# The maxima of a duo rounded and split on POOL instead of VectorE

## The chip, the cores and the metric

The kernel runs on one core of a Trainium2 chip. The metric is the time of one execution on the device in microseconds (us). TensorE (PE) multiplies, ScalarE (ACT) takes exponentials and copies out of PSUM, VectorE (DVE) reduces and does elementwise work, POOL (GpSimd) does elementwise work in SBUF, SyncE (SP) issues the transfers.

## The reference, cut to what matters

A decoder of two layers over x (4 x 512 x 128) with a context of 4 x 154 x 128: six blocks, each followed by a layer norm. The change lies in two of them, the causal self-attention and the latent cross-attention of the second layer, with 16 heads of 64:

```python
# _L1_attn_ref: x (4, 512, 128), block-causal by frames of 32
dots = jnp.einsum('bhqd,bhkd->bhqk', q, k) * scale
dots = jnp.where(mask[None, None], dots, -jnp.inf)
attn = jax.nn.softmax(dots, axis=-1)
out = jnp.einsum('bhqk,bhkd->bhqd', attn, v)
# _L1_xattn_ref: queries from x (512), keys from context and x (154 + 512)
dots = jnp.einsum('bhid,bhjd->bhij', q, k) * scale
attn = jax.nn.softmax(dots, axis=-1)
out = jnp.einsum('bhij,bhjd->bhid', attn, v)
```

## The kernel before

The program makes two passes over the batch, each with J = 2 elements. In a pass the stages follow each other: self, cross, light and heavy (the routed block), causal, latent, experts. Causal and latent work in "duos": two heads at a time, 8 duos for an element, so 16 causal and 16 latent duos in a pass, numbered n = 0 to 31, and 64 in the program.

A duo goes through these steps. "duo project" makes queries and keys as a high and a low half. "duo score" multiplies queries by keys on PE (L1304; 3 items in a causal duo, 6 in a latent one), and DVE takes the negated maximum of each row (L1871) into `peaks`, which has two buffers. "duo peaks" (lines 1874 to 1880, on DVE) writes the 128x8 maxima into `peaks_x` as a bf16 value (L1879) and what the rounding left (L1880); a latent duo has its maxima in two halves, of which it first takes the minimum (L1877). "duo crest" turns `peaks_x` by matmuls on PE (L1316), and ACT copies the result (L1520). "duo dots" makes the scores again in transposed order (L1329), adds the crest to them (L1334), and ACT takes the exponential (L1529). "duo sum" multiplies by the values on PE (L1353), while POOL adds the exponentials up item by item (L2185, L2186 and L2188 in a causal duo; L2190, L2192 three times and L2195 in a latent one). "den" sums those totals on PE (L1367), "settle" takes the reciprocal on DVE (L1886) and multiplies on POOL (L2201). "end a" and "end b" project the output of an element, then come its normalisations (L1735; the root of the variance is a power on POOL, L2140).

The order of all these steps is written out by a planner: each step of duo n has a due time in windows of 12 units (`across_put`), the list is sorted by it, and every engine walks the one list and runs its own part of a step, in order. "duo peaks" of n is due at 11.9 of window n. In window n + 1 "duo crest" of n is due at 1.4, the dots from 2.8 (causal) or 2.4 (latent), the additions on POOL 3.6 or 2.3 after their dots; settle of n is due at 2.82 or 2.42 of window n + 2. So when "duo peaks" of n is due, the additions of duo n - 1 stand around it: in a causal window two come before and the third after it, in a latent window those of items 1 to 4 before and that of item 5 after it.

`link` and `step` put a semaphore on an instruction and make its own engine wait for it, where the next reads what it wrote. PE's score and dot banks go round in a ring of three pairs of PSUM banks.

Of the kernel before, what the change touches and what calls it, by code (L numbers as in the profile page):

```python
# [135 lines left out]
def decoder(nc, i, out):  # L136
# [6 lines left out]
    def sem(name):  # L143
        return ctx.enter_context(nc.semaphore(name))

    with ctx:
        self_, cross = narrow_shapes()
        light, heavy = shapes()
        causal, latent = wide_shapes()
# [41 lines left out]
        peaks = sb("peaks", [P, 2, 4, T])  # L191
        peaks_x = sb("peaks_x", [P, T, 4, 32], BF16)
# [99 lines left out]
        exp_done, recip_ready = Count(sem("exp_done")), Count(sem("recip_ready"))  # L292
        probs_ready = Count(sem("probs_ready"))
        duo_projected, duo_high, duo_halved = sem("duo_projected"), sem("duo_high"), sem("duo_halved")
        duo_scored, duo_peaked, duo_split = sem("duo_scored"), sem("duo_peaked"), sem("duo_split")
        duo_dotted, duo_exp = sem("duo_dotted"), sem("duo_exp")
        duo_summed, duo_taken = sem("duo_summed"), sem("duo_taken")
# [365 lines left out]
        def duo_scores_done(n, k):  # L663
            return sum(len(duos[m][0].score_packs) for m in range(n)) + k + 1
# [118 lines left out]
        with nc.Fori(0, B // J) as turn_:  # L783
            with nc.Block() as block:
# [921 lines left out]
                def _(dve):  # L1706
                    def link(ins):

                        ins.then_inc(dve_step.sem, 1)
                        dve.wait_ge(dve_step.sem, dve_step.next("dve"))  # L1710
# [154 lines left out]
                    def duo_score(st, n, item):  # L1865
                        at = 2 * (ring2["duo score", st.name, n, item] % RING)
                        dve.wait_ge(duo_scored, duo_scores_done(n, item))
                        for r, t, tiles, c0, w in st.peaks[item]:
                            dst = peaks[:, n % 2, r:r + 2, t:t + tiles]
                            src = psum[:, at:at + 2, c0:c0 + tiles * w].rearrange("p h (t c) -> p h t c", t=tiles)  # L1870
                            ins = dve.tensor_reduce(dst, src, AXX, ALU.max, negate=True)  # L1871
                        ins.then_inc(duo_peaked, 1)

                    def duo_peaks(st, n):
                        dve.wait_ge(duo_peaked, duo_scores_done(n, len(st.score_packs) - 1))
                        if st is latent:
                            link(dve.tensor_tensor(peaks[:, n % 2, 0:2, :], peaks[:, n % 2, 0:2, :], peaks[:, n % 2, 2:4, :], ALU.min))  # L1877
                        m = peaks[:, n % 2, 0:2, :].rearrange("p r t -> p t r")
                        link(dve.tensor_copy(peaks_x[:, :, 0:4:2, 0], m))  # L1879
                        dve.tensor_tensor(peaks_x[:, :, 0:4:2, 1], m, peaks_x[:, :, 0:4:2, 0], ALU.subtract).then_inc(duo_split, 1)  # L1880

                    def settle(n):
                        if n >= 2:
# [183 lines left out]
                    for what, st, *k in order:  # L2067
                        if what == "score":
                            maximum(st, *k)
                        elif what == "reciprocal":  # L2070
                            reciprocal(st, *k)
                        elif what == "turn":
                            turn(st, *k)
                        elif what == "weigh":
                            weigh(st, *k)
                        elif what == "prep":
                            narrow(st, *k)
                        elif what == "quad score":
                            quad_score(st, *k)
                        elif what == "peaks":  # L2080
                            split_peaks(st, *k)
                        elif what == "untangle":
                            untangle(st, *k)
                        elif what == "norm":
                            norm(st, *k)
                        elif what == "norm2":
                            norm2(st, *k)
                        elif what == "context":
                            variance([(c_tok[k[0]][0:n, m, :], n) for m, (k0, n) in enumerate(CT)])
                        elif what == "context2":  # L2090
                            context2(*k)
                        elif what == "route":
                            route_scores(*k)
                        elif what == "zero":
                            zero(*k)
                        elif what == "value":
                            value(st, *k)
                        elif what == "project":
                            project(st, *k)
                        elif what == "duo project":  # L2100
                            duo_project(st, *k)
                        elif what == "duo score":
                            duo_score(st, *k)
                        elif what == "duo peaks":
                            duo_peaks(st, *k)
                        elif what == "settle":
                            settle(*k)
                        elif what == "end b":
                            end_b(st, *k)
                        elif what == "descent":  # L2110
                            descent_start()
                        elif what == "descend":
                            descent(*k)
                        elif what == "descended":
                            descended()
                        elif what == "columns":
                            columns()
                        elif what == "pick":
                            pick(*k)
                        elif what == "end0":  # L2120
                            end0(*k)
                        elif what == "end":
                            end(st, *k)
                        elif what == "end2":
                            end2(st, *k)
                        elif what == "expert logits":
                            expert_logits(*k)
                        elif what == "expert weights":
                            expert_weights(*k)
# [5 lines left out]
                def _(pool):  # L2135
# [36 lines left out]

                    step.n = 0

                    def add_up(st, n, item):

                        if item == 0:
                            return
                        pool.wait_ge(duo_exp, duo_dots_done(n, item))
                        e, t = dense[n % 2], total[n % 2]  # L2180
                        if item == 1 and n >= 2:
                            pool.wait_ge(misc.ready, misc.at["den", n - 2])
                        if st is causal:
                            if item == 1:
                                step(pool.tensor_tensor(t[:, :, P:S], e[:, :, P:S], e[:, :, S:2 * S - P], ALU.add))  # L2185
                                step(pool.tensor_tensor(t[:, :, 3 * P:S], t[:, :, 3 * P:S], e[:, :, 2 * S - P:2 * S], ALU.add))  # L2186
                            else:
                                pool.tensor_tensor(t[:, :, 2 * P:S], t[:, :, 2 * P:S], e[:, :, 2 * S:2 * S + 2 * P], ALU.add).then_inc(totals_ready, 1)  # L2188
                        elif item == 1:
                            step(pool.tensor_tensor(t[:, :, :], e[:, :, 0:S], e[:, :, S:2 * S], ALU.add))  # L2190
                        elif item < 5:
                            step(pool.tensor_tensor(t[:, :, :], t[:, :, :], e[:, :, item * S:(item + 1) * S], ALU.add))  # L2192
                        else:
                            own = slice(0, C - P)
                            pool.tensor_tensor(t[own, :, :], t[own, :, :], e[own, :, item * S:(item + 1) * S], ALU.add).then_inc(totals_ready, 1)  # L2195
# [19 lines left out]
                    for what, st, *k in order:  # L2215
                        if what == "reciprocal":
                            normalise(st, *k)
                        elif what == "dots" and st is self_:
                            cut(*k)
                        elif what == "quad score" and st is cross and k[1] == 0:  # L2220
                            rest_keys(k[0])
                        elif what == "duo sum":
                            add_up(st, *k)
                        elif what == "settle":
                            settle(*k)
                        elif what in ("end", "norm", "context", "end b"):
                            root()
# [49 lines left out]
```

## Time and profile before

| | us |
|---|---|
| median of 3 runs | 2298.23 |
| lowest and highest run | 2295.77, 2312.85 |
| profiled execution | 2305.46 |
| its span | 2303.9 |
| causal and latent stages, first pass | about 440 to 1045 |
| causal and latent stages, second pass | about 1577 to 2190 |

All times of the rows are of the one profiled execution, from the start of its span. A matmul group is shown with the number of instructions merged into it; what stands in brackets is how long the engine had been idle before it and what ended the idle time. Ends of matmuls are modelled, and durations on POOL are rough.

### The profile page before, as it was taken

To read this page: it belongs to the slowest core of one execution; us is meant where nothing else is said; L and a number is where in the kernel's file an instruction comes from. 1 tells how busy PE (TensorE), PEld (TensorE's weight loads), DVE (VectorE), ACT (ScalarE), POOL (GpSimd) and SP (SyncE) were. 2 spreads that over 40 slices of the span, in tenths; PEclk is the share of its full clock that TensorE was granted. 3 is DMA by queue.
4 is the path that set the end of the run, shared out by engine and by line. 5 is a ranking of instruction groups with operands and counts; after the bars stand their busy time and mean duration, and the time that the engine had idled before them with its cause. 6 is when DMAs were issued, how large, how long until landed. Compare 5 with 4: busy or idle time off the path is not lost. (4 is left out here: it accounts for less than half of the span.)

```text
span 2303.9 us, 32872 instructions
## 1 busy us (share of the span) xinstructions
PE 1997.6 (87%) x12772; PEld 849.2 (37%) x12772; DVE 1406.1 (61%) x2801; ACT 885.9 (38%) x1492; POOL 806.8 (35%) x842
## 2 busy tenths in 40 slices
PE   7998767799898999898969877678999989989798
PEld 2223345444332333224623324454433323323255
DVE  5545594476776666654446547745676776766444
ACT  2544444243433443342225544342433334434321
POOL 2321231143344554661013203212333455635600
PEclk6869879899999999998979998799999999999899
DMA  3000000100001000000030000001000010000000
GB/s 109 1 1 1 1 1 1 44 1 1 1 1 55 1 1 1 1 1 0 5 115 1 1 1 1 1 1 44 1 1 1 1 55 1 1 1 1 1 1 10
DMA packets 24399, 27.02 MB, mean 12 GB/s; under 512 B 2885, under 2 KB 20398, under 8 KB 23726
## 3 DMA queue, kind: packets, MB, share of 16 engines
q1 hardware_dynamic: 24238, 24.83, 3.5%
q8 instruction: 106, 1.74, 0.3%
q14 instruction: 55, 0.45, 0.1%
HBM read 23.77 MB, written 1.05 MB: 11 GB/s over the span
## 5 line engine op out<-in xcount | busy, mean ns | idle before, releaser
L1871 DVE TENSOR_REDUCE peaks<-psum 128x2 f32<-128x1024 f32 (+3 forms) x320 | 308.0, 972 | 233.4 <-PE psum L1304 151.4
L1529 ACT ACTIVATE arena<-psum 128x1024 f32<-128x1024 f32 (+2 forms) x288 | 280.9, 975 | 290.9 <-PE psum L1334 290.9
L1353 PE MATMUL psum<-arena,v_arena 128*64 128x512 f32 (+4 forms) x1280 | 303.0, 561 | 0.4
L1886 DVE RECIPROCAL hx<-psum 128x512 f32<-128x512 f32 x64 | 214.9, 3358 | 104.8 <-PE psum L1367 104.8
L1329 PE MATMUL psum<-qk 64*128 64x512 f16 (+4 forms) x1920 | 235.5, 352 | 30.4 <-DVE qk L1863 10.4
L2192 POOL TENSOR_TENSOR arena<-arena 128x1024 f32<-128x1024 f32 x96 | 225.6, 2350 | 69.2 <-ACT arena L1529 65.2
L2201 POOL TENSOR_TENSOR o_arena<-o_arena,hx 128x512 f32<-128x512 f32 x64 | 81.1, 1267 | 473.6 <-DVE hx L1886 473.6
L1818 DVE TENSOR_REDUCE peaks<-psum 128x4 f32<-128x616 f32 (+2 forms) x160 | 150.4, 947 | 121.2 <-PE psum L982 56.0
L1304 PE MATMUL psum<-qk 64*128 64x512 f16 (+4 forms) x2304 | 213.5, 306 | 10.8 <-DVE qk L1863 7.9
L2166 POOL TENSOR_SCALAR arena<-arena,rden 128x128 f32<-128x128 f32 (+1 forms) x160 | 84.0, 526 | 307.7 <-DVE rden L1912 307.5
L2140 POOL TENSOR_TENSOR rstd<-ve,neg_half 128x4 f32<-128x4 f32 x40 | 40.6, 1016 | 384.9 <-DVE ve L1729 378.1
L1304 PEld LDWEIGHTS psum<-qk 64*128 64x128 f16 x2304 | 83.2, 95 | 165.4 <-issue 106.5
L1329 PEld LDWEIGHTS psum<-qk 64*128 64x128 f16 (+1 forms) x1920 | 70.3, 94 | 183.2 <-issue 71.9
L2150 POOL TENSOR_SCALAR_AFFINE_SELECT arena<-arena 128x256 f32<-128x256 f32 x192 | 72.8, 407 | 174.5 <-ACT arena L1587 174.0
L1621 ACT ACTIVATE arena<-psum,negmax 128x128 f32<-128x128 f32 (+1 forms) x160 | 61.9, 388 | 158.7 <-DVE negmax L1899 158.3
L1242 PE MATMUL psum<-x_t,w_b 128*128 128x512 f32 x256 | 115.9, 594 | 3.0 <-DVE arena L2052 3.0
L1353 PEld LDWEIGHTS psum<-arena,v_arena 128*64 128x64 f32 (+1 forms) x1280 | 67.1, 136 | 116.4 <-issue 105.5
L1587 ACT ACTIVATE arena<-psum 128x768 f32<-128x768 f32 (+1 forms) x96 | 82.7, 881 | 43.8 <-PE psum L1012 43.2
L1506 ACT ACTIVATE qk<-psum 128x512 f16<-128x512 f32 x64 | 38.2, 597 | 151.6 <-PE psum L1282 151.6
L1652 ACT ACTIVATE arena<-psum 128x512 f32<-128x512 f32 x72 | 43.0, 597 | 135.0 <-PE psum L1242 129.7
L1103 PE MATMUL psum<-qk 128*128 128x128 f32 (+1 forms) x320 | 81.9, 356 | 14.9 <-ACT arena L1621 12.6
L1899 DVE TENSOR_REDUCE negmax<-psum 128x1 f32<-128x128 f32 (+1 forms) x160 | 50.4, 315 | 67.2 <-PE psum L1103 62.8
(301 smaller groups left out, 3492.8 us busy)
## 6 DMA issues: line engine op xcount, KB each, us to landing
w_b<-in_w_e SPq DMA_DIRECT2D x4, 1024.0 KB, 7.0
w_b<-in_w_qkv SPq DMA_DIRECT2D x2, 1536.0 KB, 9.6
w_a<-in_w_kv SPq DMA_DIRECT2D x2, 1024.0 KB, 5.7
x_t<-in_x_t SPq DMA_DIRECT2D x4, 256.0 KB, 3.0
x<-in_x SPq DMA_DIRECT2D x4, 256.0 KB
w_a<-in_w_kvl SPq DMA_DIRECT2D x2, 512.0 KB, 4.7
w_b<-in_w_o SPq DMA_DIRECT2D x2, 512.0 KB, 10.5
w_a<-in_w_ql SPq DMA_DIRECT2D x2, 512.0 KB, 3.5
```

Of the source, the lines that this page charges most:

```text
L1103: mm = pe.matmul(s[:, 0:w], q[:, t * P:(t + 1) * P], keys[:, k0:k0 + w], start=True, stop=True)
L1242: pe.matmul(bk[:, :], w[:, c * P:(c + 1) * P], x_t[j][:, :], start=True, stop=True).then_inc(ln.ready, 1)
L1304: mm = pe.matmul(banks[h][:, c0:c0 + k1 - k0], q[own, a, t * P:(t + 1) * P], keys[own, b, k0:k1], start=(e == 0 and (a, b) == (0, 0)), sto ...
L1329: pe.matmul(banks[h][0:k1 - k * P, c0:c0 + q1 - q0], keys[own, a, k * P:k1], q[own, b, q0:q1], start=(e == 0 and (a, b) == (0, 0)), stop=T ...
L1353: mm = pe.matmul(sums_bank[64 * h:64 * h + 64, q0:q1], v_wide[0:rows_, k, P * p + 64 * h:P * p + 64 * h + 64], dense[n % 2][0:rows_, h, at ...
L1529: act.activation(dense[n % 2][0:rows_, :, c0:c1], psum[0:rows_, at:at + 2, 0:c1 - c0], ACT.Exp).then_inc(duo_exp, 1)
L1587: act.activation(dst, src, ACT.Exp).then_inc(dots_exp, 1)
L1818: dve.tensor_reduce(dst, src, AXX, ALU.max, negate=True).then_inc(quad_peaked, 1)
L1871: ins = dve.tensor_reduce(dst, src, AXX, ALU.max, negate=True)
L1886: dve.reciprocal(share[n % 2], bk[:, :]).then_inc(misc.free, 1)
L2166: pool.tensor_scalar(pr, pr, rden[:, ug % 2, t:t + 1], 1.0, ALU.mult, ALU.mult).then_inc(probs_ready.sem, 1)
L2192: step(pool.tensor_tensor(t[:, :, :], t[:, :, :], e[:, :, item * S:(item + 1) * S], ALU.add))
```

## The change

The copy and the subtraction of "duo peaks" go from DVE to POOL, for causal and latent duos, at the same place of the list. The minimum of a latent duo stays on DVE and signals POOL by a new semaphore. For causal duos DVE does nothing at this step. DVE's first reduction of a duo now waits until the maxima of two duos before have been split, as it writes the same buffer of `peaks`. No transfer is touched.

```diff
--- before.py
+++ after.py
@@ -292,6 +292,7 @@
         exp_done, recip_ready = Count(sem("exp_done")), Count(sem("recip_ready"))
         probs_ready = Count(sem("probs_ready"))
         duo_projected, duo_high, duo_halved = sem("duo_projected"), sem("duo_high"), sem("duo_halved")
+        duo_least = sem("duo_least")
         duo_scored, duo_peaked, duo_split = sem("duo_scored"), sem("duo_peaked"), sem("duo_split")
         duo_dotted, duo_exp = sem("duo_dotted"), sem("duo_exp")
         duo_summed, duo_taken = sem("duo_summed"), sem("duo_taken")
@@ -1865,6 +1866,8 @@
                     def duo_score(st, n, item):
                         at = 2 * (ring2["duo score", st.name, n, item] % RING)
                         dve.wait_ge(duo_scored, duo_scores_done(n, item))
+                        if item == 0 and n >= 2:
+                            dve.wait_ge(duo_split, n - 1)
                         for r, t, tiles, c0, w in st.peaks[item]:
                             dst = peaks[:, n % 2, r:r + 2, t:t + tiles]
                             src = psum[:, at:at + 2, c0:c0 + tiles * w].rearrange("p h (t c) -> p h t c", t=tiles)
@@ -1872,12 +1875,9 @@
                         ins.then_inc(duo_peaked, 1)
 
                     def duo_peaks(st, n):
+
                         dve.wait_ge(duo_peaked, duo_scores_done(n, len(st.score_packs) - 1))
-                        if st is latent:
-                            link(dve.tensor_tensor(peaks[:, n % 2, 0:2, :], peaks[:, n % 2, 0:2, :], peaks[:, n % 2, 2:4, :], ALU.min))
-                        m = peaks[:, n % 2, 0:2, :].rearrange("p r t -> p t r")
-                        link(dve.tensor_copy(peaks_x[:, :, 0:4:2, 0], m))
-                        dve.tensor_tensor(peaks_x[:, :, 0:4:2, 1], m, peaks_x[:, :, 0:4:2, 0], ALU.subtract).then_inc(duo_split, 1)
+                        dve.tensor_tensor(peaks[:, n % 2, 0:2, :], peaks[:, n % 2, 0:2, :], peaks[:, n % 2, 2:4, :], ALU.min).then_inc(duo_least, 1)
 
                     def settle(n):
                         if n >= 2:
@@ -2101,7 +2101,7 @@
                             duo_project(st, *k)
                         elif what == "duo score":
                             duo_score(st, *k)
-                        elif what == "duo peaks":
+                        elif what == "duo peaks" and st is latent:
                             duo_peaks(st, *k)
                         elif what == "settle":
                             settle(*k)
@@ -2172,6 +2172,16 @@
 
                     step.n = 0
 
+                    def duo_peaks(st, n):
+
+                        pool.wait_ge(duo_peaked, duo_scores_done(n, len(st.score_packs) - 1))
+                        if st is latent:
+                            pool.wait_ge(duo_least, n - first_duo["latent", 0] + 1)
+                        q = st.nq
+                        m = peaks[:, n % 2, 0:2, 0:q].rearrange("p r t -> p t r")
+                        step(pool.tensor_copy(peaks_x[:, 0:q, 0:4:2, 0], m))
+                        pool.tensor_tensor(peaks_x[:, 0:q, 0:4:2, 1], m, peaks_x[:, 0:q, 0:4:2, 0], ALU.subtract).then_inc(duo_split, 1)
+
                     def add_up(st, n, item):
 
                         if item == 0:
@@ -2221,6 +2231,8 @@
                             rest_keys(k[0])
                         elif what == "duo sum":
                             add_up(st, *k)
+                        elif what == "duo peaks":
+                            duo_peaks(st, *k)
                         elif what == "settle":
                             settle(*k)
                         elif what in ("end", "norm", "context", "end b"):
```

## Rows read from the trace of the kernel before

**Rows 1.** The page, part 1: busy us (share) xinstructions of each engine.

```profile
PE 1997.6 (87%) x12772; PEld 849.2 (37%) x12772; DVE 1406.1 (61%) x2801; ACT 885.9 (38%) x1492; POOL 806.8 (35%) x842
```

**Rows 2.** Who waited for whom, whole span: us in total, times, longest us.

```profile
PE psum L1316 <- DVE peaks_x L1880: 23.6, 28, 1.3
```

**Rows 3.** Timeline of PE, first pass: start us, us, engine, line, operation, [idle <-releaser].

```profile
583.18 0.40 PE L1316 MATMUL psum<-ident_bf,peaks_x 128*128 128x128 bf16 x4 [1.25 <-DVE peaks_x L1880]
...
595.22 0.55 PE L1329 MATMUL psum<-qk 64*128 64x256 f16 x6 [3.97 <-DVE qk L1863]
...
722.83 0.40 PE L1316 MATMUL psum<-ident_bf,peaks_x 128*128 128x128 bf16 x4 [0.88 <-DVE peaks_x L1880]
...
913.21 0.40 PE L1316 MATMUL psum<-ident_bf,peaks_x 128*128 128x128 bf16 x4 [0.30 <-DVE peaks_x L1880]
...
1001.83 0.40 PE L1316 MATMUL psum<-ident_bf,peaks_x 128*128 128x128 bf16 x4 [0.90 <-DVE peaks_x L1880]
...
1019.49 0.40 PE L1316 MATMUL psum<-ident_bf,peaks_x 128*128 128x128 bf16 x4 [1.26 <-DVE peaks_x L1880]
```

**Rows 4.** Timeline of DVE in one latent window of the first pass.

```profile
812.38 0.80 DVE L1871 TENSOR_REDUCE peaks<-psum 128x4 f32<-128x616 f32 x1 [3.71 <-PE psum L1304]
813.22 1.19 DVE L1877 TENSOR_TENSOR peaks<-peaks 128x8 f32<-128x8 f32 x1
...
814.66 2.24 DVE L1880 TENSOR_TENSOR peaks_x<-peaks,peaks_x 128x8 bf16<-128x8 f32 x1
```

**Rows 5.** Timeline of POOL in the same window.

```profile
812.03 2.35 POOL L2192 TENSOR_TENSOR arena<-arena 128x1024 f32<-128x1024 f32 x1 [2.17 <-ACT arena L1529]
814.50 2.34 POOL L2195 TENSOR_TENSOR arena<-arena 26x1024 f32<-26x1024 f32 x1
```

**Rows 6.** Tile peaks: instructions, ns min/median/max, first and last start us, forms.

```profile
L1879 DVE CAST peaks_x<-peaks x64: 184/186/1274, 453.3 to 2156.9; 128x8 bf16<-128x8 f32 x64
L1880 DVE TENSOR_TENSOR peaks_x<-peaks,peaks_x x64: 195/198/2243, 453.5 to 2157.2; 128x8 bf16<-128x8 f32 x64
...
L1877 DVE TENSOR_TENSOR peaks<-peaks x32: 166/1210/1247, 665.1 to 2155.9; 128x8 f32<-128x8 f32 x32
```

**Rows 7.** Timeline of PE in the same latent window.

```profile
815.00 1.07 PE L1353 MATMUL psum<-arena,v_arena 26*64 26x512 f32 x4
816.96 0.40 PE L1316 MATMUL psum<-ident_bf,peaks_x 128*128 128x128 bf16 x4 [0.89 <-DVE peaks_x L1880]
...
819.01 1.08 PE L1367 MATMUL psum<-arena,ones_f 128*64 128x512 f32 x4
```

**Rows 8.** Timeline of POOL in the cross-attention stage, four copies as one row.

```profile
142.25 0.98 POOL L2159 COPY qk<-o_arena 32x26 f16<-32x26 f16 x4
```

**Rows 9.** Groups by line and form: xcount | busy us, mean ns.

```profile
L2190 POOL TENSOR_TENSOR arena<-arena 128x1024 f32<-128x1024 f32 x32 | 75.4, 2357 | 0.0
...
L1880 DVE TENSOR_TENSOR peaks_x<-peaks,peaks_x 128x8 bf16<-128x8 f32 x64 | 70.0, 1094 | 2.2
...
L2140 POOL TENSOR_TENSOR rstd<-ve,neg_half 128x4 f32<-128x4 f32 x40 | 40.6, 1016 | 384.9 <-DVE ve L1729 378.1 <-DVE ve L1743 6.4
...
L2186 POOL TENSOR_TENSOR arena<-arena 128x256 f32<-128x256 f32 x32 | 23.8, 742 | 2.5
```

**Rows 10.** Timeline of POOL in a steady causal window.

```profile
546.23 1.27 POOL L2188 TENSOR_TENSOR arena<-arena 128x512 f32<-128x512 f32 x1
```

**Rows 11.** Timeline of PE in the same causal window.

```profile
546.59 0.40 PE L1316 MATMUL psum<-ident_bf,peaks_x 128*128 128x128 bf16 x4
```

**Rows 12.** Timeline of POOL at the last duo of the first pass.

```profile
1012.18 7.20 POOL L2192 TENSOR_TENSOR arena<-arena 128x1024 f32<-128x1024 f32 x3
```

**Rows 13.** Waits of PE in the first pass from 440 to 1045 us.

```profile
PE psum L1367 <- POOL arena L2195: 5.3, 2, 5.0
...
PE psum L1329 <- DVE qk L1859: 4.8, 2, 4.4
...
PE psum L1279 <- DVE qk L1863: 4.4, 1, 4.4
```

## The prediction

> **What bounds the kernel now.** I read the page's busy shares first, then who waited for whom, then the timelines of four engines in one latent window and one causal window. TensorE (PE) is busy for 87% of the span [rows 1], so an edit pays only where PE stands idle. One list of such places belongs to this change: PE's crest matmul (L1316) waited 28 times for VectorE's subtraction L1880, 23.6 us in all [rows 2]. A pass is half of the program and each pass has the same 14 of these waits. Nine of the 14 are latent windows in which PE stands for 0.88 to 0.92 us, some 8.1 us a pass (the first and the last of the nine in [rows 3]). Another latent window has 0.30, the last duo of the pass has 1.26, and one causal window 1.25 [rows 3]; the first duo of each stage has the rest.
>
> Why VectorE (DVE) is late is seen in one latent window. Its last reduction ends at 813.18 (812.38 + 0.80). Then come three instructions on 128x8 elements: the minimum takes 1.19 us and ends at 814.41, a copy follows, and the subtraction runs from 814.66 to 816.90 [rows 4]. At the same time POOL adds totals from 812.03 to 814.38 and from 814.50 to 816.84 [rows 5]. Both long instructions of DVE end within 0.1 us of the end of an addition on POOL. They are small: the shortest of the 32 minima took 166 ns and the shortest of the 64 subtractions 195 ns, the longest 1247 and 2243 [rows 6]. So in this stage DVE doesn't work for those 3.4 us, it stands behind POOL's additions. PE has finished its previous matmul at 816.07 (815.00 + 1.07) and starts the crest at 816.96 [rows 7].
>
> **The change, part by part.** *Removed from DVE:* the copy and the subtraction of all 64 duos. In the latent stage the blocked subtraction goes away; the minimum stays on DVE and stays blocked by the addition that runs when it comes.
>
> *Added to POOL:* a copy and a subtraction of 128x8, with a wait between. The trace has no such pair on POOL, so I bound it. Four copies of 32x26 with a wait after each took 0.98 us [rows 8], 0.245 each with the wait. Additions took 742 ns for 256 elements and 2357 for 1024 [rows 9]: 2.10 ns an element, which leaves about 0.20 us at no elements and 0.22 at eight. So the pair is 0.245 + 0.22, near 0.47; with the way in, I take 0.5. The lower end is 0.4, if the second costs no more than a copy without its wait. The upper end is the only small two-input instruction of POOL in the trace, the power of 128x4 at 1016 ns [rows 9]: 2.1 for the pair if both cost that. A power is more work than a copy or a subtraction, and the copies row shows that POOL's small instructions can be short, so I stay at 0.5.
>
> *Its place in POOL's queue, latent.* The planner's times put the step behind the addition of item 4 and ahead of that of item 5. In the window shown, item 4 ends at 814.38 and the minimum at 814.41, so POOL can start near 814.5 and is done near 815.0; PE comes to the crest at 816.07 and finds it ready with 1.0 us to spare. The 0.89 goes, in each of the nine, and so does the 0.30: a gain of 8.4 us a pass. Behind the step, item 5's addition starts about 0.6 later and ends near 817.45 instead of 816.84; PE's matmul of the totals (L1367) stood at 819.01 [rows 7] and comes at 818.1, so it still finds it done, with 0.7 to spare.
>
> *Its place, causal.* Here POOL's queue is settle, two additions (L2185, L2186), the step, the third addition (L2188). In the steady windows POOL came free for L2188 at 546.23 [rows 10]; the step now takes that place and ends near 546.73. PE started its crest at 546.59 without having waited [rows 11], so it waits for about 0.2. The delay is not made up, because the next settle hangs on PE's totals and DVE's reciprocal behind this crest: each such window pays again. There are 4 of these windows a pass; in the others PE has value matmuls or output projections between, or POOL is not yet that late. Cost: 0.8 a pass.
>
> *One causal window gains.* The wait of 1.25 [rows 3] comes because DVE's four normalisations stand ahead of the copy in its queue; POOL has none there. But the next long wait, 3.97 for DVE's L1863 [rows 3], starts from DVE's own chain, which becomes shorter by only the two instructions that leave it, 0.4, and what it had idled. I take 0.6 of the 1.25; the ends are 0.4 and 1.25.
>
> *Where POOL makes it later.* In the first duo of either stage nothing blocks DVE, and its 0.19 + 0.20 [rows 6] becomes 0.5 and a hop: 0.15 lost, twice a pass. In the last duo the additions of items 2 to 4 run as one block until 1019.38 [rows 12]; DVE's subtraction slipped in right at its end and PE started at 1019.49 [rows 3]. POOL's step begins only then: crest and item 5 come 0.55 later. This is the one place where the totals are PE's wait already (L1367 for POOL's L2195, 5.3 us in 2 [rows 13]), so the 0.55 goes through to the end of the pass.
>
> *The wait added on DVE* (the reduction of item 0 waits for the split of two duos before) is met a whole window earlier; it costs nothing, and one reduction of delay if that were wrong.
>
> Sum for a pass: -8.4 - 0.6 + 0.8 + 0.3 + 0.55 = -7.35 us, for two passes -14.7. From the profiled execution's own 2305.46 that is 2290.8. That execution lies 7.2 above the median of 2298.23, within what the three runs spread (2295.77 to 2312.85); taken off the median the sum gives 2283.5, and I say 2283, 0.6% less. Over 1% either way (under 2275.2, over 2321.2) is about what a measurement of this kernel can tell from no change.
>
> **Rivals.** *POOL is the slower engine for it, mildly.* DVE needs 0.39 for the pair when nothing blocks it [rows 6]; if POOL took twice that, 0.8, each tight causal window would lose 0.5, the last duo 0.85 and the two first ones 0.45 each: -8.4 - 0.6 + 2.0 + 0.85 + 0.9 = -5.25, or -10.5: 2288. Against it speak the fixed part of 0.20 in [rows 9] and the copies. The Trainium skill, GPSIMD Engine Reference, section Engine selection, advises VectorE for elementwise work and puts GpSimd at about half its speed on two inputs; by that the time would be this 2288.
>
> *Slower: the small pair is dear on POOL.* If both cost what the power costs, 2.1, the step in the latent window ends near 816.6: 0.55 of each 0.89 comes back, and item 5 ends near 819.05, by when PE wants the totals at 818.7, so the gain is gone. The four tight causal windows lose 1.8 each, of the other twelve I let five lose two thirds of that, the last duo loses 2.15, the two first ones 1.75 each: 7.2 + 6 + 2.15 + 3.5 = 19 a pass, less 0.6: 37 in all, 2335. The mechanism decides at a pair of about 1.3 us, where causal losses reach the latent gain. For it speaks only the power row; against it the copies at 0.245.
>
> *Nothing is won.* The two engines share a path, as [rows 4, 5] show: work that leaves one for the other could stand in the same queue, with the crest freed and the totals late instead. It takes 0.7 more delay at item 5 than I count before PE waits at L1367, and 1.6 more before all of the 0.89 has turned into that wait: 2298. The Trainium skill, Perfetto Trace Analysis, section Optimizing Scalar/DVE Operations, warns that moving work between these two might not help, because they share a port; by that it is this 2298.
>
> *More is won.* DVE is rid of about 2.4 us a latent window [rows 4, 6], and PE has other long waits for DVE: 4.8 us at L1329 for L1859, 4.4 at L1279 for L1863 [rows 13], 3.97 in the causal window. These come where DVE's normalisations and router run against POOL's additions. If 6 of these 13 us went too in each pass, 12 more in all: 2271. Against it: those chains begin at a reciprocal that waits for PE, and the blocking there stays.
>
> **How the numbers follow.** Forecast 0.60; POOL mildly slower 0.13; nothing won 0.11; more won 0.10; slower 0.06. The predicted time is that of the first, 2283. Of the cases' weight the fourth, and 0.02 of the first, lie beyond -1%: faster 0.12. The last, and 0.01 of the third, lie beyond +1%: slower 0.07. Same: 0.81. The range goes down to the case of more won and up past nothing won, with the spread of a median: 2270 to 2303, leaving out the slow case and the outer half of the fast one.
>
> **What would show it.** Right: L1316's wait on the latent windows is gone, and where it is left its releaser is POOL; the minimum still takes some 1.2 us; a pair of about 0.5 on POOL; the distance of crests falls by 0.9 in steady latent windows and rises by about 0.2 in steady causal ones; DVE's busy time falls by the 70 us of the subtraction [rows 9] and the copy's share, and the span follows only where PE had stood. Wrong: the small instructions on POOL at 0.5 us or more, a wait of PE for L2195 in every latent window, or the long waits for L1859 and L1863 grown or shrunk by microseconds, which would mean that the order in which DVE and POOL meet has shifted.

## The result and the profile after

The changed kernel takes 2293.97 us (median of 20 runs, 2270.63 to 2301.82) against 2309.73 for the kernel before, measured again with 20 runs (2287.25 to 2326.06). The ratio, of means, is 0.9927, with a 95% interval of 0.9899 to 0.9956: 16.7 us or 0.7% less. The forecast of 14.7 us less lies inside the interval (10.2 to 23.3 us). Executions over 1.5% above the fastest of their kernel count as slow and are left out of all ratios; the traces of two runs below (nothing moved, POOL waits; and three duos on DVE) are of slow ones, and their steady windows are the same as in the traces of fast ones.

Whole spans of single executions are no measure for 10 us here: the first crest of the program comes between 429 and 454 us in the profiles of this study, though all these kernels do the same up to there. So the traces are compared by the distances between crests (starts of the crest matmul), which repeat to 0.02 us where the clock is the same. A window is the distance from one crest to the next, and is named by the crest that it leads to.

| first pass, us | before | after |
|---|---|---|
| first to last crest | 565.70 | 559.52 |
| of it causal (crests 0 to 15) | 197.78 | 197.30 |
| of it latent (crests 15 to 31) | 367.92 | 362.22 |
| steady latent window | 20.26 | 19.46 |
| steady causal window | 11.18 | 11.24 to 11.36 |
| window into crest 10, into crest 11 | 15.24, 16.64 | 13.93, 17.29 |
| window into the last crest | 17.66 | 18.37 |
| second pass, first to last crest | 568.95 | 556.85 |

With the wait of the first crest (0.16 longer) the first pass is 6.0 us shorter, and the second 11.9. The two passes run the same work, so this difference needs a reason. It lies in five windows, into crests 11, 19, 24, 26 and 27, in which TensorE's granted clock was not at the full level throughout (0.80 to 0.94 in at least one of the four passes; in all other windows 0.99 or 1.00). These five win 0.2 us in the first pass and 6.1 in the second. The other 26 win 5.9 and 6.0.

In the changed kernel the lines of PE and DVE are some numbers further on: the crest matmul is L1317, the totals L1368, the minimum L1880, the split on POOL L2182 and L2183, item 5's addition L2205. The first fence is part 1 of the page after, to be read against [rows 1]:

```profile
PE 2005.8 (87%) x12772; PEld 851.7 (37%) x12772; DVE 1317.0 (57%) x2673; ACT 884.2 (39%) x1492; POOL 831.1 (36%) x970
```

DVE is 89 us less busy, POOL 24 us more. Next, the waits of PE in the first pass from 440 to 1045 us (total, times, longest), against [rows 13]:

```profile
PE psum L1368 <- POOL arena L2205: 5.6, 2, 5.3
PE psum L1330 <- DVE qk L1864: 5.2, 2, 4.0
...
PE psum L1330 <- DVE qk L1860: 4.8, 2, 4.4
...
PE psum L1280 <- DVE qk L1864: 4.2, 1, 4.2
...
PE psum L1317 <- POOL peaks_x L2183: 3.1, 3, 1.8
```

The crest's 14 waits of 11.8 us have become three of 3.1: the two first duos of the stages and the last duo. The long waits for DVE stand as they were.

One latent window after, DVE, then POOL, then PE, against [rows 4], [rows 5] and [rows 7]:

```profile
799.98 1.19 DVE L1880 TENSOR_TENSOR peaks<-peaks 128x8 f32<-128x8 f32 x1
801.88 1.23 DVE L1874 TENSOR_REDUCE peaks<-psum 128x2 f32<-128x1024 f32 x1 [0.70 <-POOL peaks_x L2183]
```

```profile
798.80 2.35 POOL L2202 TENSOR_TENSOR arena<-arena 128x1024 f32<-128x1024 f32 x1 [2.17 <-ACT arena L1530]
801.33 0.22 POOL L2182 CAST peaks_x<-peaks 128x8 bf16<-128x8 f32 x1 [0.18 <-DVE peaks L1880]
801.63 0.24 POOL L2183 TENSOR_TENSOR peaks_x<-peaks,peaks_x 128x8 bf16<-128x8 f32 x1
801.80 2.33 POOL L2205 TENSOR_TENSOR arena<-arena 26x1024 f32<-26x1024 f32 x1
```

```profile
801.76 1.07 PE L1354 MATMUL psum<-arena,v_arena 26*64 26x512 f32 x4
802.77 0.40 PE L1317 MATMUL psum<-ident_bf,peaks_x 128*128 128x128 bf16 x4
...
804.99 1.08 PE L1368 MATMUL psum<-arena,ones_f 128*64 128x512 f32 x4
```

The minimum is held up as before (1.19, until POOL's addition ends at 801.15). POOL's pair runs from 801.33 to 801.87. PE comes to the crest at 802.77 and doesn't wait; item 5's addition ends at 804.13, 0.86 before PE wants the totals.

### The profile page after: what moved, and what is told of

Its sections match the earlier page's. It is cut to its first block and busy times, and to the rows that moved or that the text cites. A ratio compares the mean times of both kernels' runs of the same rounds, so it can differ in the third digit from the quotient of the medians.

```text
span 2292.6 us, 32928 instructions
## 1 busy us (share of the span) xinstructions
PE 2005.8 (87%) x12772; PEld 851.7 (37%) x12772; DVE 1317.0 (57%) x2673; ACT 884.2 (39%) x1492; POOL 831.1 (36%) x970
## 3 DMA queue, kind: packets, MB, share of 16 engines
q8 instruction: 106, 1.74, 0.3%
```

## The experiments

Each edit is against the changed kernel, but for the two marked as against the kernel before. The distance and its two parts are those of the first pass, and the distance of the second stands behind them; the ratio is to the kernel before, with its 95% interval. The kernel before has 565.70 and 568.95.

| run | first to last crest, us | causal | latent | second pass | ratio |
|---|---|---|---|---|---|
| the change | 559.52 | 197.30 | 362.22 | 556.85 | 0.9927 (0.9899 to 0.9956) |
| latent duos only on POOL | 560.03 | 197.77 | 362.26 | 560.04 | 0.9962 (0.9929 to 0.9995) |
| causal duos only on POOL | 568.57 | 196.65 | 371.92 | 565.49 | 1.001 (0.998 to 1.004) |
| nothing moved, POOL waits | 559.13 | 197.77 | 361.36 | 559.25 | 0.9942 (0.9894 to 0.999) |
| scrap work on DVE | 560.97 | 198.68 | 362.29 | 560.26 | 0.9945 (0.9912 to 0.9977) |
| POOL's pair three times | 575.04 | 207.53 | 367.51 | 575.01 | 1.0135 (1.0084 to 1.0186) |
| crest ahead of the sums | 555.55 | 196.72 | 358.83 | 555.57 | 0.9916 (0.9884 to 0.9948) |
| and three duos on DVE | 555.16 | 197.13 | 358.03 | 556.27 | 0.985 (0.9774 to 0.9926) |
| POOL waits for the norms | 549.74 | 193.18 | 356.56 | 549.72 | 0.9855 (0.982 to 0.9891) |
| nothing moved, all waits | 548.45 | 194.20 | 354.25 | 548.41 | 0.9809 (0.9765 to 0.9853) |
| all on the change | 545.38 | 193.56 | 351.82 | 545.29 | 0.981 (0.9766 to 0.9853) |

**One stage at a time.** The split is chosen by stage on both engines; the second run has `causal` in its place.

```diff
+        def on_pool(st):
+            return st is latent
...
-                        elif what == "duo peaks":
+                        elif what == "duo peaks" and on_pool(st):
```

> Only the latent duos are split on POOL; causal duos are split on VectorE as before. Measure: the distance from the first to the last crest (PE L1316 or its counterpart) of the first pass, 565.7 us in the kernel before (197.8 causal, 367.9 latent) and 559.5 in the changed one (197.3 and 362.2). Theory (the gain is the end of the blocked subtraction in latent windows, the causal part is worth under 1 us): causal 197.8, latent 362.2, together 560.0, steady latent windows 19.46 instead of 20.26; ratio to the kernel before 0.993. Rival (VectorE being lighter is what pays, wherever): the causal part brings its share, so about half of the gain is gone, 563.

> Only the causal duos are split on POOL; latent duos are split on VectorE as before. Theory: causal 197.3, latent 367.9, together 565.2 against 565.7 before; the one causal window with normalisations ahead of the split gets 1.3 us shorter and the next one 0.65 longer; ratio 1.000 within what can be measured. Rival (VectorE being lighter pays): about half of the 6.2 us, 562.5, ratio 0.996.

The latent half alone gives 362.26 in its latent part, the same as the change, and 19.45 in steady windows; causal stays at 197.77. Its ratio alone, 0.9962, would allow half of the gain as well as all of it; it is the distances of both passes, 560.03 and 560.04, that put the rival's 563 out.

The causal half alone can't be told from the kernel before by its ratio. Its windows into crests 10 and 11 are 13.92 and 16.67: the first is 1.3 shorter, as expected, but the second is not 0.65 longer. Its latent part is 4 us longer than before, which wasn't expected: 3.2 of it lie in the windows into crests 24 and 26, each 1.6 longer. The first of them begins with matmuls at the low level of TensorE's clock (granted clock 0.53 for 3.6 us; six L1333 in 1.42 us there, 0.82 elsewhere), 1.1 us behind a crest's wait of 0.91 of the kind that steady windows have too. This comes without the edit too: the second pass of the kernel before has the same two windows as long (21.79 and 29.20, at a granted clock of 0.92 and 0.94), and the second pass of this run has not (20.25 and 27.56). So the gain is in the main in the latent windows, and the causal part is worth 0.5 to 1.2 us a pass; that much of the theory stands.

**The same gain with nothing moved** (against the kernel before). POOL holds back item 5 until DVE has split the next duo:

```diff
                         else:
+                            if n + 1 < len(duos):
+                                pool.wait_ge(duo_split, n + 2)
                             own = slice(0, C - P)
```

> The kernel before, all splitting on VectorE, with one wait added on POOL: the last addition of a latent duo (item 5) starts only when the maxima of the next duo have been split. Nothing is moved. Theory (what cost was that POOL's addition of item 5 began before VectorE's subtraction and held it up): the subtraction falls from 2.2 us to 0.2, the crest no longer waits, steady latent windows 19.46, the first latent and the last duo keep their time of before; first to last crest 559.0, ratio 0.992 to 0.993, as good as the change or a little better. Rival (what pays is that VectorE has fewer instructions): no gain, 565.7, ratio 1.000. Rival (POOL's additions are themselves on the path): slower than before by the delay of 0.5 us a window, 573.

The same window: DVE, POOL and PE of this run.

```profile
808.71 1.18 DVE L1877 TENSOR_TENSOR peaks<-peaks 128x8 f32<-128x8 f32 x1
809.93 0.19 DVE L1879 CAST peaks_x<-peaks 128x8 bf16<-128x8 f32 x1
810.15 0.20 DVE L1880 TENSOR_TENSOR peaks_x<-peaks,peaks_x 128x8 bf16<-128x8 f32 x1
```

```profile
810.52 2.34 POOL L2197 TENSOR_TENSOR arena<-arena 26x1024 f32<-26x1024 f32 x1 [0.65 <-DVE peaks_x L1880]
```

```profile
811.50 0.40 PE L1316 MATMUL psum<-ident_bf,peaks_x 128*128 128x128 bf16 x4
```

The subtraction that took 2.24 us in [rows 4] takes 0.20, the crest has no wait, the steady windows are 19.46, and the distance is 559.13 (559.25 in the second pass). The last window, 17.84, is 0.18 longer than before, which wasn't expected. So the gain is not that DVE is lighter, nor that POOL does the work: it is that a long addition on POOL no longer begins between DVE's two small instructions. By the ratio this run and the change can't be told apart.

**DVE's work put back, off the path** (cut; `scrap` is a part of the tile `o_den` that nobody reads).

```diff
+                        m = peaks[:, n % 2, 0:2, :].rearrange("p r t -> p t r")
+                        link(dve.tensor_copy(scrap[:, :, 0:4:2, 0], m))
+                        link(dve.tensor_tensor(scrap[:, :, 0:4:2, 1], m, scrap[:, :, 0:4:2, 0], ALU.subtract))
```

> The changed kernel, and VectorE still does a copy and a subtraction of the same size for each duo, into a place that nobody reads. The crest hangs on POOL's split alone, VectorE has all its instructions back. Theory (only the way to the crest matters, VectorE's time as such is hidden): first to last crest 559.5 to 560.5, steady latent windows 19.5, ratio 0.993 to 0.994; the scrap subtraction is again blocked for 2 us or so by POOL's additions. Rival (VectorE being lighter pays): the gain goes, 565, ratio 0.999.

The latent part is 362.29: unchanged. The causal part is 1.38 longer, 0.89 of it in the window into crest 11, whose wait for DVE's L1865 grows to 5.0; so the distance, 560.97, lies above the 560.5 expected at most. One half of the expectation failed: the scrap subtraction was mostly not held up, because POOL was at its own small pair then, as the row of that tile shows (ns min/median/max):

```profile
L1886 DVE TENSOR_TENSOR o_den<-peaks,o_den x64: 194/196/2208, 429.1 to 2131.5; 128x8 bf16<-128x8 f32 x64
```

So this run gave back DVE's instructions, but not its blocked time. That blocked time alone, off the path, would cost nothing was not tried.

**How dear POOL's step may be.**

```diff
+                        for _ in range(2):
+                            step(pool.tensor_copy(peaks_x[:, 0:q, 0:4:2, 0], m))
+                            step(pool.tensor_tensor(peaks_x[:, 0:q, 0:4:2, 1], m, peaks_x[:, 0:q, 0:4:2, 0], ALU.subtract))
                         step(pool.tensor_copy(peaks_x[:, 0:q, 0:4:2, 0], m))
```

> The changed kernel with POOL's copy and subtraction done three times over, so that the step takes about 1.8 us instead of 0.54. Theory (POOL's step is free only up to the 0.9 us by which it is ahead of PE in a latent window, and in a steady causal window it lies on the loop crest, totals, reciprocal, settle, additions, crest): steady latent windows 19.85 instead of 19.46, steady causal windows 12.5 instead of 11.24, the last duo 1.2 later; first to last crest 569 (566 to 572), slower than the kernel before (565.7) by a few us a pass, ratio 1.00 to 1.01. Rival (the place in POOL's queue doesn't matter, only that VectorE is free): 559.5, ratio 0.993.

The first and the last of POOL's rows of a step, and PE's two waits in the first pass:

```profile
834.52 0.22 POOL L2183 CAST peaks_x<-peaks 128x8 bf16<-128x8 f32 x1 [0.19 <-DVE peaks L1880]
...
836.02 0.24 POOL L2186 TENSOR_TENSOR peaks_x<-peaks,peaks_x 128x8 bf16<-128x8 f32 x1
```

```profile
PE psum L1317 <- POOL peaks_x L2186: 19.4, 22, 3.0
PE psum L1368 <- POOL arena L2208: 7.7, 10, 5.6
```

The step takes 1.74 us. Steady causal windows are 12.44, as expected; steady latent ones 20.00, a little above 19.85. The distance is 575.04 and not 569: the loop through POOL holds in more causal windows than I had counted (seven between 12.37 and 12.68), and the causal part alone is 10.2 longer. 2.2 of that is the window into crest 1, 12.22 instead of 10.06, which begins behind a wait of 1.94 and has a granted clock of 0.86. The rival, that POOL's place is free, is out. From 0.54 to 1.74 us the distance rises by 15.5, or 13 us for each us of the step; on that line it meets the 565.7 of before at a step of 1.0 us (0.54 + 6.18 / 13). This is a rough estimate, a straight line through two points.

**What took back a tenth.** Due time of the sums' copy, so that ScalarE (ACT) copies the crest first in latent duos:

```diff
-            across_put(n, last + 0.4, "take duo", st, n)
+            across_put(n, last + (0.8 if st is latent and n + 2 < len(duos) else 0.4), "take duo", st, n)
```

> The changed kernel with one due time moved: in latent duos ScalarE copies the crest before it copies the sums of the duo before (take duo due 0.4 later). Theory (the 0.8 that a steady latent window won instead of 0.9 is short by what the crest's copy stands behind the copy of the sums): steady latent windows 19.30 to 19.35 instead of 19.46, first to last crest 558, ratio 0.992. Rival (the dots wait for something else): 19.46 and 559.5.

ACT in a steady window of the change, where the crest's copy (L1521) follows that of the sums (L1535) without a gap, and then of this run:

```profile
822.34 0.60 ACT L1535 ACTIVATE o_arena<-psum 128x512 f32<-128x512 f32 x1 [1.76 <-PE psum L1354]
822.84 0.59 ACT L1521 ACTIVATE ho<-psum 128x512 bf16<-128x512 f32 x1
```

```profile
824.27 0.60 ACT L1521 ACTIVATE ho<-psum 128x512 bf16<-128x512 f32 x1 [2.08 <-PE psum L1317]
824.76 0.59 ACT L1535 ACTIVATE o_arena<-psum 128x512 f32<-128x512 f32 x1
```

The steady window is 19.29. With the wait for POOL gone, the dots had waited 0.17 for ACT. That is some 1.6 us of the drop to 555.55, where 558 was expected. The rest lies mostly in the window into crest 19 (granted clock 0.93, for 0.87 in the first pass of the change) and that into crest 11 (0.90 for 0.80). Against the second pass of the change, where these two windows had the same clock as here, the drop is 1.3.

**Three duos back on DVE**, on top of that:

```diff
+        def on_pool(st, n):
+            return n not in (0, 16, 31)
```

> As the run with the crest ahead of the sums, and duos 0, 16 and 31 of a pass are split on VectorE, all others on POOL. Theory (in these three nothing or too little held VectorE up, so POOL's step is only longer): the window into duo 16 is 14.2 instead of 14.47, the last one 17.7 instead of 18.37; first to last crest 557.2, ratio 0.991. Rival (the last duo is bound by POOL's additions whoever splits): 558.

The windows into crests 16 and 31 are 14.22 and 17.67, as before the change, where the run above has 14.47 and 18.23. The 0.8 is won, and the causal part is 0.4 longer in this run, because the window into crest 10 is 14.30 instead of 13.93. In it DVE's reciprocal (L1897) starts 0.37 later behind the matmuls of the totals than in the run above; why was not settled. The ratio of 0.985 rests on two executions, and the traces show no such gain over the run above.

**The other long waits are of the same kind.** POOL starts no addition until DVE has normalised the latent stage's input:

```diff
                         elif what == "settle":
                             settle(*k)
+                        elif what == "norm2" and st is latent:
+                            pool.wait_ge(tokens_ready, tokens_at("latent", "norm", *k))
```

> The changed kernel with a wait on POOL behind the root of the latent stage's input norms: it starts no further addition until VectorE has done the four normalisations. Nothing else is moved. Theory (VectorE's other long stalls are of the kind that the change removed: small instructions held up by POOL's additions, and here too it is enough that POOL lets them go first): PE's wait of 4.0 for L1864 in the causal part and that of 4.2 in the latent part fall under 1 us, the low clock behind them goes too, windows 11 and 19 get shorter by 4 to 6 us each; first to last crest 549 (546 to 552), ratio 0.983 (0.980 to 0.987). Rival (POOL's additions come too late for it): windows 11 and 19 keep their length or the totals wait, 559 or more.

DVE's four normalisations in the window into crest 19, first of the change, then of this run, with POOL's next addition:

```profile
718.47 5.42 DVE L1736 TENSOR_SCALAR xs<-x,mv,rstd 128x128 f32<-128x128 f32 x4
```

```profile
716.52 1.20 DVE L1736 TENSOR_SCALAR xs<-x,mv,rstd 128x128 f32<-128x128 f32 x4
```

```profile
717.80 2.36 POOL L2200 TENSOR_TENSOR arena<-arena 128x1024 f32<-128x1024 f32 x1 [0.93 <-DVE xs L1736]
```

POOL starts its addition 0.9 us later, and the normalisations take 1.20 instead of 5.42. The window into crest 11 falls from 17.29 to 13.17 and that into crest 19 from 26.45 to 19.48. PE's wait of 4.2 is gone; that of 4.0 in the window into crest 11 is still 1.9, not under 1 as expected. Both windows win more than their waits did, because the low clock behind the waits goes too: the granted clock rises from 0.80 and 0.87 to 1.00 in both. The distance is 549.74, 9.8 less than the change in the first pass and 7.1 less in the second.

**A version that beats both, in two ways.** The first (against the kernel before) moves nothing: it has the wait ahead of item 5, that for the normalisations, and the crest's copy ahead of the sums'. The second is the change with the three duos on DVE, the wait for the normalisations and the crest's copy ahead.

```diff
+                                pool.wait_ge(duo_split, n + 2)
...
+                            pool.wait_ge(tokens_ready, tokens_at("latent", "norm", *k))
...
+            across_put(n, last + (0.8 if st is latent and n + 2 < len(duos) else 0.4), "take duo", st, n)
```

> The kernel before with nothing moved from VectorE: POOL waits ahead of item 5 for the next duo's split and behind the latent norms' root for the normalisations, and ScalarE copies the crest ahead of the sums in latent duos. Theory (the order in which the two engines meet is all of the gain): steady latent windows 19.3, windows 11 and 19 at 13 and 19.5, first to last crest 546 to 549, ratio 0.984. Rival (a part of the gain needs the work to be on POOL): 2 to 4 us a pass longer than the run that has the split on POOL as well.

> The changed kernel with all that paid: duos 0, 16 and 31 split on VectorE, the crest copied ahead of the sums, POOL waiting for the latent normalisations. Theory: the gains lie in different windows and add: steady latent windows 19.3, windows 11 and 19 at 13 and 19.5, last window 17.7; first to last crest 545 to 547, ratio 0.983 (0.979 to 0.987). Rival (what one wins another gives back): 549, as with the wait for the normalisations alone.

Both have 19.29 in steady latent windows, 17.7 in the last one, and 13.1 and 19.3 into crests 11 and 19. Their ratios are the same, 0.9809 and 0.981, and neither interval reaches that of the change. By the traces the second is 3.07 us a pass shorter, which is the rival's size; but 1.66 of that is the window into crest 26 (28.75 and 27.09), and 0.81 the one into crest 27 (28.02 and 27.21). There the granted clock differs (0.94 and 1.00, then 0.88 and 0.94), in both passes. Where the splitting is done doesn't decide it: the run with the wait for the norms alone splits on POOL and has 28.74 and 27.90, at 0.94 and 0.88. What brings the low clock there was not settled. The other 0.6 lies in the causal part, where the window into crest 10 is 15.24 and 14.30. So the order of the two engines is nearly all of the gain, and that POOL does the splitting may be worth a little or nothing.

## Why the prediction was right, and where a step missed

- *The nine latent waits and the 0.30*: predicted 8.4 a pass. All ten are gone. In the first pass the nine windows became 7.35 shorter together and not 8.1, and the tenth, into crest 26, 0.47. ACT's order took 0.1 to 0.17 from most of them, and gave 0.16 to the windows into crests 21 and 25, which had had no wait. I had followed the crest on PE and POOL and left out who copies it next.
- *What the clock took*: nothing was counted. The windows into crests 11, 19 and 27 hold a wait of about 4 us or more, after which PE runs at its low level for a time, and that time differs between executions of the same work. In the first pass it was longer after the change: the window into crest 19 won only 0.46, and that into crest 27 lost 0.83. In the second pass the window into crest 19 won 1.74 (granted clock 0.87 before, 0.93 after), and that into crest 27 lost 0.06. Over the six runs that have the wait and the latent crest freed, the window into crest 19 was between 24.97 and 26.45 in the first pass. The windows into crests 24 and 26 won 2.33 and 2.11 in the second pass, as the kernel before had a stretch at the low level there (granted clock 0.92 and 0.94). In the window into crest 24 such a stretch came in two of the four passes that have the crest's wait of 0.9 ahead of it, and in none of the 18 that have no such wait; that the change does away with it is not shown.
- *POOL's pair*: estimated 0.47 to 0.5, measured 0.54 (0.219 + 0.24 and a gap of 0.08). The bound of 2.1 was far off: against DVE's 0.39 the pair is 1.4 times as long. By the Trainium skill, GPSIMD Engine Reference, section Engine selection, two-input elementwise work takes about twice as long on GpSimd; here the two-input one took 0.24 against 0.20, so the measurement decides for this size.
- *The steady causal windows*: predicted 0.2 in each of four and not made up, 0.8 a pass. Measured 0.12, 0.05, 0.18 and 0.05; of the sum of 0.40 the next windows with slack took back 0.21 (0.11 and 0.10). So this step failed: the delay is neither 0.2 in each nor permanent. The loop itself is there, as the run with three pairs shows (12.44 in each).
- *The causal window that gains*: predicted 0.6 net, with the next window taking back the rest. The window into crest 10 became 1.31 shorter in both passes. The next was 0.65 longer in the first, where its granted clock was 0.80 for 0.90 before, and 0.03 shorter in the second, at 0.90 in both. So 0.66 in the first pass is near the forecast by chance: at the same clock nothing was taken back, and the term was half of what it should be.
- *First duos and last duo*: predicted 0.15, 0.15 and 0.55; measured 0.16, 0.25 and 0.71, where the run with these duos on DVE gives the last two back. One reading was wrong: in the last duo of the kernel before the subtraction didn't slip in behind POOL's block, it began at 1017.23 and took 2.20, held up until the block's end.
- *Sum*: predicted 7.35 a pass, 14.7 in all; measured 6.0 in the first pass and 11.9 in the second by the crests, and 16.7 (10.2 to 23.3) by the runs. The 26 windows at the full clock win 5.9 and 6.0, where the terms that fall into them come to 6.05: ACT's order and the first and last duos took more than was counted, the causal windows cost less, and the misses nearly cancel. In the five windows with the low clock the terms come to 1.45 (0.9, 0.9 and 0.3, less 0.65), and the first pass won 0.2 there, the second 6.1; for the clock the sum has no term. So the mechanism was right, and that the total comes near 14.7 is in part luck.
- *The price that decides*: predicted 1.3 us, estimated from the run with three pairs about 1.0, for the causal loop costs more windows than I had let lose.
- *Nothing is won*, the rival that the totals would be late instead, did not come: item 5 was ready 0.86 before PE, for 0.7 foreseen. The Trainium skill, Perfetto Trace Analysis, section Optimizing Scalar/DVE Operations, says that moving work between the two engines might not help since they share a port. The trace agrees about the sharing (1.19 us for the minimum, until POOL's addition ends), and the ratio says that the move helped by 0.7%: the work changed its place in a queue, ahead of the addition that had held it up.
- *More is won* did not come by itself: the waits for L1860 and L1864 stayed at 4.4, 4.2 and 4.0. But its ground was right. Two of the three fell, to nothing and to 1.9, when POOL waited for DVE, and by the ratio that was worth about as much again as the change (0.9927 to 0.9855). For the third, behind the router's gates, it was not tried.

## What to carry to other kernels

Where two engines hold each other up, look at what runs on the other engine in the very stretch in which a small instruction is long, and ask whether the long one could simply start after it: a wait of 0.65 us on POOL in nearly every latent window did what moving the work did, and two waits a pass elsewhere, of 0.67 and 0.93, won about as much again. A step that is moved to another queue is paid by its place there; compare the margins on each loop (0.9 us in a latent window, none in a steady causal one) with its length. And follow the freed engine one step further, to whoever copies out what it made.

## What the runs showed of the hardware that was not expected

- An instruction of DVE with one SBUF tensor as input is held up too. The four normalisations (128x128 each, with columns for mean and scale) took 5.42 us against additions of POOL and 1.20 without; in the kernel before, the one causal copy of 128x8 that meets an addition of POOL took 1.27 us (from 558.53, the addition from 558.50 to 559.76), the others about 0.19 [rows 6].
- The small instructions of POOL are nearly as short as those of DVE: the copy and the subtraction of 128x8 took 219 and 237 ns (median), against 186 and 198 on DVE [rows 6].
- After a wait of 4.4 us PE's matmuls ran at the low level of the clock, and how long differed between two executions of the same work. Six L1329 take 0.82 us at the full level. After the change the fifth group of matmuls behind the wait was still slow (1.43; granted clock 0.50 from 916.53 to 922.39, and 1.00 from there to the crest):

```profile
916.53 1.46 PE L1330 MATMUL psum<-qk 64*128 64x512 f16 x6 [4.40 <-DVE qk L1860]
917.79 0.63 PE L1335 MATMUL psum<-ho,ones_of 64*128 64x512 bf16 x2
918.35 1.97 PE L1354 MATMUL psum<-arena,v_arena 128*64 128x512 f32 x4
920.26 0.95 PE L1305 MATMUL psum<-qk 64*128 64x154 f16 x12
921.14 1.43 PE L1330 MATMUL psum<-qk 64*26 64x512 f16 x6
```

In the kernel before, the last of these five took 0.82 (granted clock 0.51 from 932.48 to 937.01, then 1.00). So a window with a long wait in it is a poor place to read an edit of half a microsecond, and the profile's granted clock of a window is worth a look before two windows are compared.
